# Patch products of a vision tower: warm-up removed, second and third tile held for two chunks of a table

### Which function is being tuned?

```python
tok = jnp.einsum('bnd,de->bne', patches, W_emb) + b_emb
tok = jnp.concatenate([cls, tok], axis=1) + pos_embedding      # 38 tokens of 192
...
avg_wte = jnp.mean(wte, axis=0)                                # 50257 x 192
Vv = xn[:, None, :, :] - avg_wte[None, None, None, :]
out = jnp.einsum('bhst,bhte->bhse', attn, Vv)
```

### What was edited?

The 20 warm-up matmuls ahead of the patch products go, with the wait for the zeros that they read. Ahead of tiles 1 and 2 TensorE now waits until table chunk 2 and chunk 3 have landed.

```diff
@@ -73,7 +73,6 @@
-PATCH_WARMED = 20
@@ -406,15 +405,13 @@
         def patch_pe(pe):
-            zeros = staged[:, 0:2 * P].bitcast(BF16)
-            pe.wait_ge(cnt("zeroed").sem, cnt("zeroed").done(0))
-            for _ in range(PATCH_WARMED):
-                nc.tensor.matmul(bank[:, BANKS - 1, :], zeros[:, 0:P], zeros, start=True, stop=True)
             pe.wait_ge(load_early, 16 * EARLY_LOADS)
             pe.wait_ge(cnt("rows_ready").sem, cnt("rows_ready").done(0))
             summed = cnt("patch_sum")
             for t in range(TILES):
                 own = slice(t * P, t * P + ROWS[t])
+                if t:
+                    pe.wait_ge(*loaded(t + 1))
                 for k in range(PATCH_K):
                     nc.tensor.matmul(bank[0:ROWS[t], t, 0:DIM], patches[:, k, own], w_emb[:, k, :], start=(k == 0), stop=False)
```

### What did one profiled run look like?

The page is one execution under the profiler, slowest core; times in us unless marked ns, Lnnn a source line. Parts: engine busy times, 40 slices in busy tenths (PEclk is TensorE's granted clock), DMA queues, the critical chain, the costliest instruction groups (busy, mean ns, idle before and its releaser), DMA issues.

```text
span 645.3 us, 9001 instructions; the slowest of 8 cores (630.2 to 645.3 us)
## 1 busy us (share of the span) xinstructions
PE 532.5 (83%) x3241; PEld 411.1 (64%) x3263; DVE 446.1 (69%) x818; ACT 334.7 (52%) x691; POOL 118.1 (18%) x144
## 2 busy tenths in 40 slices
PE   5546586369999899988777678899799999989996
PEld 2314384135576899965555544798468856679995
DVE  1479857564627998857779995576586355589985
ACT  1766652612346777637556622454354434677861
POOL 0000000021510000015257752000263216000000
PEclk9956597667678888998567779999999999989999
DMA  8999999999100244430000000198000000005200
GB/s 245 338 346 341 344 340 344 319 349 331 48 1 1 87 172 154 143 131 2 1 1 0 0 2 0 43 321 312 11 1 2 3 1 0 1 1 179 80 1 14
DMA packets 9421, 80.80 MB, mean 125 GB/s; under 512 B 1281, under 2 KB 1826, under 8 KB 2466
## 3 DMA queue, kind: packets, MB, share of 16 engines
q1 hardware_dynamic: 9378, 80.23, 36.4%
HBM read 80.00 MB, written 0.23 MB: 124 GB/s over the span
## 4 chain that ended last, share of the span: by engine, by line
PE 56%; DVE 18%; DMA 12%; ACT 5%; issue 4%; DVEq 1%; POOL 1%; ACTq 1%; SPq 1%; PEldq 0%; POOLq 0%; PEld 0%
DMA slot<-in_wte 12%; PE bank L1576 10%; PE bank L1610 10%; PE bank L308 6%; PE bank L1256 3%; DVE arena L2525 3%; PE bank L702 2%; PE bank L691 2%; PE bank L668 2%; PE bank L1853 2%; ACT slot L460 1%; DVE wte_parts L481 1%; PE bank L373 1%; PE bank L1849 1%; PE bank L1864 1%
## 5 line engine op out<-in xcount | busy, mean ns | idle before, releaser
L308 PE MATMUL bank<-resident 128*128 128x512 bf16 (+1 forms) x333 | 89.9, 405 | 19.7 <-POOL rounded L2150 7.9
L1610 PE MATMUL bank<-split_mem 128*128 128x304 f32 x480 | 76.4, 310 | 6.3 <-DVE split_mem L1731 3.7
L1576 PE MATMUL bank<-split_mem 128*128 128x304 f32 x480 | 78.6, 314 | 0.9 <-ACT wide L1653 0.9
L308 PEld LDWEIGHTS bank<-resident 128*128 128x128 bf16 x355 | 34.4, 105 | 65.5 <-issue 19.4
L1610 PEld LDWEIGHTS bank<-split_mem 128*128 128x128 f32 x480 | 71.4, 197 | 7.3 <-issue 4.2
L1576 PEld LDWEIGHTS bank<-split_mem 128*128 128x128 f32 x480 | 72.8, 201 | 1.7 <-ACT wide L1653 1.4
L460 ACT ACTIVATE slot<-slot 128x896 f32<-128x896 f32 x45 | 42.1, 938 | 20.2 <-DMA slot<-in_wte 20.2
L481 DVE TENSOR_REDUCE wte_parts<-slot 128x3 f32<-128x2688 f32 x12 | 35.4, 2950 | 16.1 <-DMA slot<-in_wte 16.1
L1731 DVE TENSOR_TENSOR split_mem<-wide,split_mem 128x608 fp32r<-128x608 f32 x48 | 38.0, 791 | 11.6 <-ACT split_mem L1642 11.0
L2164 POOL TENSOR_TENSOR arena<-arena 128x608 f32<-128x608 f32 x24 | 35.7, 1487 | 25.3 <-DVE arena L2513 15.9
L2525 DVE TENSOR_TENSOR_SCAN arena<-arena,bank 128x304 f32<-128x304 f32 x48 | 35.0, 771 | 4.5 <-ACT arena L2400 2.5
(11 more groups left out here) (379 smaller groups left out, 1134.6 us busy)
## 6 DMA issues: line engine op xcount, KB each, us to landing
slot<-in_wte SPq DMA_DIRECT2D x27, 1344.0 KB, 16.9
slot<-in_experts SPq DMA_DIRECT2D x24, 1344.0 KB, 7.3
late<-in_late SPq DMA_DIRECT2D x1, 3360.0 KB, 26.6
late<-in_wo SPq DMA_DIRECT2D x1, 1728.0 KB, 17.9
slot<-in_wte SPq DMA_DIRECT2D x3, 448.0 KB, 10.1
rest<-in_rest SPq DMA_DIRECT2D x1, 1281.0 KB, 13.2
arena<-in_patches SPq DMA_DIRECT2D x1, 912.0 KB
arena<-in_w_emb SPq DMA_DIRECT2D x1, 576.0 KB
```

The costliest lines, as they stand in the source:

```text
L308: nc.tensor.matmul(bank[:, b, first:], constants[:, 0:P], constants[:, first:], start=True, stop=True)
L1576: last = nc.tensor.matmul(bank[:, n % 4, 0:TOKENS], r32(w), r32(x), start=(i == 0), stop=(i == len(pairs) - 1))
L1610: last = nc.tensor.matmul(bank[:, y, 0:TOKENS], r32(w2[:, f, own:own + P]), r32(x), start=(e == 0 and f == 0 and i in (0, 3)), stop=(e == ...
```

### How long did it take before?

| | |
|---|---|
| median of 3 runs | 650.48 us (649.68 to 651.88) |
| profiled execution: its own time / span in the trace | 647.05 us / 645.3 us |
| PE, DVE, ACT, POOL busy | 83%, 69%, 52%, 18% |
| DMA engines busy from 8 to 160 us, each stretch that was asked for | 98% to 101% |
| table chunks (`slot<-in_wte`) in the chain that ended last | 12% of the span, the largest entry |
| last wait for a table chunk in the chain | ends at 130.35 us |
| granted TensorE clock 0 to 30 us / 30 to 60 us | 1.00 / 0.50 to 0.51 |

### What was expected?

The prediction took the table's DMA stream to bound the kernel up to 130 us; 650.5 us plus about 3.7 for a stream pause, the full clock perhaps returning within tile 2, gave 654.2 us, range 650.2 to 658.5 eight times in ten.

### What happened to the run time?

The edit cost 1.0% of the run time.

The changed kernel takes 658.61 us (median of 5 runs) beside 650.43 us before; the ratio is 1.0105, with a 95% interval of 1.0078 to 1.0131, so 5 to 8.5 us slower, 6.8 us in the middle. Beside them stands a mark that the clock hardly touches: the start of the last sum over the table (`wte_sum`), the instant at which the table's stream has done its work. Before, it came at 131.4 us on a core granted 0.857 and at 131.5 us on one granted 0.902.

What follows compares the result with a forecast made beforehand.

Steps and rivals of the forecast that it cites:

- the table's stream binds: Up to 130 us: the DMA engines never rest, and TensorE's early work counts only if it makes the stream pause.
- the warm-ups overlap the wait for the patches: Before the patch tiles: the 20 warm-ups took 7.10 us, and removing them was to save nothing.
- the tiles run at half speed without the warm-ups: Patch tiles on TensorE: without the full clock a tile was to take 5.3 us instead of about 2.65.
- The start of the second stage: After tile 2: forecast between 33 and 35.6 us instead of 23.15, about 10 to 12.5 us later.
- the pause: Table stream ahead of chunk 8, issued after ACT's late sum of chunk 3: 3 to 5.5 us, passed to the table's end.
- strongest way to the other side: Table stream: chunk 3 lands earlier or an idle queue starts faster, so no pause: 650.5 us; within 0.3% given 0.27.
- the rest of the 10 to 12.5 us: Second stage's delay beyond the 3 to 5.5 us pause: to be absorbed by ACT's and DVE's waits for chunks.

### Why was the prediction right in kind and short in size?

The main cause, shown by runs: holding tile 1 of the patch products starts the second stage 10 us later (33.1 us instead of 23.1), and with it all the work of ACT and DVE that frees the table's slots. The stream had less than that in its queue, so it rested and ran slower afterwards, and the table was done, by the start of the last sum over it, 5.05 us later (137.05 us instead of 132.0, medians of the cores) and on the latest core 8.2 us later (141.4 instead of 133.2). With only tile 1 held and the warm-ups kept, the kernel took 655.89 us beside 650.73; with both tiles held and the warm-ups kept, 645.6 us beside 638.4 and 640.4 with all cores granted about 0.9 of the clock. With the warm-ups alone removed it took 637.5 to 640.2 us at that clock, as before.

- That the table's stream binds, and TensorE's early work only through it, was right. From the last sum over the table to the end of the span it was 513.9 us before and 515.4 us after, and of the two halves of the change only the hold, which made the stream rest, cost time.
- That the warm-ups overlap the wait for the patches, so that removing them saves nothing, was wrong. The patches were ready at 10.67 us and tile 0 began behind the warm-ups at 14.67; without them it began at 10.8 to 11.6 us. It changed nothing in the sum, as tile 1 was held to 24 us or later anyway, but with no hold it pays for the slow tiles: the second stage then began at 23.55 us.
- That the tiles run at half speed without the warm-ups, about 5.3 us each, was right: 4.18 and 1.01 us for tile 0. The first fourteen warm-ups ran slow as well, 0.43 us apart where the last six were 0.20 us apart. The Trainium skill, TensorE: Matmul & The Clock Gate, Part 1, says that the array is throttled by default and that activity releases it. By that rule, the trace agrees: 4.2 us for twelve matmuls after an idle 8.16 us, and on six of the eight cores 2.15 us for the twelve of tile 2, once the array had worked again. The forecast did not say that this slowness is the hold's as much as the missing warm-ups': with them kept and tile 1 held, the twelve matmuls of tile 1 still took 3.92 us.
- The start of the second stage, forecast between 33 and 35.6 us, was right by the median, 33.1 us; on the eight cores it lay between 32.3 and 34.9, on four of them below 33.
- The step that failed is the pause: one of 3 to 5.5 us, ahead of chunk 8 alone, with chunk 7 landing at 45.2 us behind an unbroken stream. Chunk 8 was issued when the forecast said (47.31 us on the slowest core, forecast 45 to 47.5), and the engines did rest ahead of it (busy share 0.12 from 46 to 50 us). But chunk 7 was itself waiting for a slot, that of chunk 2, which ACT sums only in the second stage: it was issued at 39.61 us instead of 27.87, when the engines had already run dry (busy share 0.17 from 38 to 42 us). So the stream rested twice. Summed over stretches of 4 us, the idle share from 24 to 140 us came to 4.7 to 9.2 us per core (median 5.6) where the kernel before had 1.0 to 2.4 us (median 1.6). That is about 4 us more by the median, inside the forecast's 3 to 5.5, and 7.4 and 7.6 us more on the two latest cores, which is outside it; and the latest core sets the time. That the median fell inside was luck, as one of its two rests was not in the sum.
- A term was missing: from 52 to 80 us the engines moved 316 to 327 GB/s in the changed kernel and 341 to 346 before, at the same busy share. With 322 and 343 as the middle, 28 us at 21 GB/s less is 28 x 21 / 343 = 1.7 us. Together with the 4 us of rest that is 5.7 us, near the 5.05 us by which the median last sum is late. On the slowest core, at 318 GB/s, it is 7.4 + 2.0 = 9.4 us, and its last sum came 9.4 us behind the median of before. What lowers the rate is open; it came in both other kernels with the hold (315 to 330 GB/s at a busy share of 0.99 to 1.00) and not where only the warm-ups were removed (338 to 342). That a shorter queue does it is a guess that no run tested.
- The forecast's strongest way to the other side, that the stream never pauses and all of the delay is absorbed, did not come about.
- That the rest of the 10 to 12.5 us is absorbed by ACT's and DVE's waits for chunks was right in kind: 10 us of delay became 5.05 us by the median, though 8.2 us on the latest core. But the absorbing was counted on too simply. When ACT summed chunks 2 and 3 early, with all else as changed, the kernel was still 3.7 us slower (ratio 1.0057, 1.0027 to 1.0088); when DVE summed chunk 4 early too, 4.4 us (ratio 1.0069, 1.0035 to 1.0103), and the rest had moved to 68 to 72 us, where the stream waited for the slot of chunk 8, whose sum began at 68.20 us instead of 56.54. The two slots that the forecast looked at were only the first to be due; the late start of ACT and DVE reached later ones.
- The predicted 654.2 us lies below the 658.61 us measured, with the range (650.2 to 658.5) ending just below that median; the ratio puts the kernel at 657.3 us beside 650.5. The direction and the path were right; the pause ahead of chunk 7 and the slower stream were left out.

Not settled: how much delay of the second stage the stream bears for nothing. By the medians, no run produced a delay between 0.4 and 9.5 us. The smallest on a single held core was 8.0 us (its second stage began at 31.16 us, with both tiles held and the warm-ups kept), and its last sum came 2.6 us later than the median of before; on the core of the same execution that began 5.2 us later still it came another 7.0 us later. That reads as if a good part of the first 8 us were borne and nothing of what came on top, but single cores differed by 3.5 us even before (129.7 to 133.2 us).

### What carries over to other kernels?

When a stream through a ring of slots binds, ask of every wait that is added anywhere which consumer of the stream starts later, and follow each slot in turn, not only the first that looks late: the transfer ahead of it may be waiting for a slot as well. A hold on an engine that is off the critical path is not free if a joint end of stage passes it to the engines that free the slots. And moving one consumer ahead in a fixed program order can make it wait for data further on: shifted by one chunk throughout, the changed kernel ended the table at 144.1 us instead of 137.05.

### What did the runs show of the hardware?

- The granted clock in the records reads 1.00 for the first 30 us of the kernel before, though its first warm-ups came 0.43 us apart and the last six 0.20 us. In the changed kernel it reads 1.00 up to 40 us on core 0, while the patch products ran at 1.2 GHz: 4.18 us for twelve matmuls beside 2.11. At the start of these traces the durations tell the level, not the record.
- A DMA busy share of 0.99 does not fix the rate: 318 GB/s and 343 GB/s were both seen over the same 28 us.
- While one core's stream rests, another's can run faster: from 48 to 50 us of the changed kernel core 1, which had transfers queued, moved 419 GB/s beside 48 on core 0, and core 5 moved 425 beside 102 on core 4; before, no core moved more than 379 in any 2 us from 34 to 54 us. What the cores share was not tested.
